# Turning the MLP half's activations with VectorE blocks and SBUF-to-SBUF transfers in place of TensorE transposes

## The diff under test

VectorE turns the 32x32 blocks of the whole tensor in place of the 128x128 transposes (one instruction over 128 x 1024, into `blocks`). Sixteen transfers from SBUF to SBUF, issued by the SP queue, then bring each block to its quadrant of partitions: x1 goes back into `x1`, x2 into `x2_turned`. The split reads from SBUF: that of x1 stays on ScalarE (high) and VectorE (low), that of x2 is wholly on VectorE. TensorE still transposes x1 of sequences 0 and 1 and x2 of sequences 0 and 15; the other fourteen of each take the new way. `blocks` serves both tensors, so each block turn waits until the transfers of the turn before it have landed.

```diff
+        def blocks_of(source, result):
+            return nc.vector.transpose(result.rearrange("p (b t r) -> p t b r", b=D // Q, t=T),
+                                       source[:].rearrange("p t (b s) -> p t b s", s=Q))
+        def turned_part(turned, q, j):
+            return (turned[j * Q:(j + 1) * Q].rearrange("p a b -> p (a b)").rearrange("p (c q n) -> p c q n", c=C,
+                                                                                    q=P // Q)[:, :, q],
+                    blocks[q * Q:(q + 1) * Q].rearrange("p (c j n) -> p c j n", c=C, j=P // Q)[:, :, j])
+        def by_token(turned, c):
+            return turned[:].rearrange("p a b -> p (a b)")[:, c * N:(c + 1) * N].rearrange(
+                "p (q t r) -> p t q r", t=T, r=Q)
 # SP queue
+            def turn_x2(i):
+                sp.wait_ge(blocks2_done, i)
+                for j in range(P // Q):
+                    for q in range(P // Q):
+                        sp.dma_start(*turned_part(x2_turned, q, j)).then_inc(s_turned2, 16)
             def mlp_step(i, ahead):
+                if exists(i, 1) and (ahead or i == S - 2):
+                    turn_x2(i)
                 if ahead:
                     load_x(i + 2)
+                    sp.wait_ge(blocks1_done, i + 1)
+                    for j in range(P // Q):
+                        for q in range(P // Q):
+                            sp.dma_start(*turned_part(x1, q, j)).then_inc(s_turned1, 16)
 # ScalarE
+            def split_x1(j):
+                act.wait_ge(s_turned1, TURN * (j - 1))
+                for c in range(C):
+                    nc.scalar.activation(in_order(x1T[0][:, c]), by_token(x1, c), ACT.Copy).then_inc(x1h_done, 1)
...
-                split(i, x2Tp, x2h_done, x2T)
+                if not exists(i, 1):
+                    split(0, x2Tp, x2h_done, x2T)
+                elif not front:
+                    split(1, x2Tp, x2h_done, x2T)
...
                 if ahead:
-                    split(i + 2, x1Tp, x1h_done, x1T)
+                    split_x1(i + 2)
                 if ahead:
-                    act.wait_ge(x2Tp, 2 * (i + 1))
+                    if exists(i, 1):
+                        act.wait_ge(blocks2_done, i)
+                    else:
+                        act.wait_ge(x2Tp, 2)
                     act.wait_ge(x2b_done, i + 1)
                     normalise(LN_R, i + 1, r2, x2)
 # VectorE
+            def x1_blocks_of(j):
+                dve.wait_ge(x1_done, T * (j + 1))
+                if exists(j, 3):
+                    dve.wait_ge(s_turned2, TURN * (j - 2))
+                blocks_of(x1, blocks[:]).then_inc(blocks1_done, 1)
+            def x2_blocks_of(j):
+                dve.wait_ge(x2_done, T * (j + 1))
+                dve.wait_ge(s_turned1, TURN * j)
+                blocks_of(x2, blocks[:]).then_inc(blocks2_done, 1)
+            def split_x2(j):
+                dve.wait_ge(s_turned2, TURN * j)
+                for c in range(C):
+                    nc.vector.tensor_copy(in_order(x2T[0][:, c]), by_token(x2_turned, c)).then_inc(x2h_done, 1)
+                for c in range(C):
+                    dve.wait_ge(x2h_done, 2 * j + c + 1)
+                    nc.vector.tensor_tensor(in_order(x2T[1][:, c]), by_token(x2_turned, c),
+                                            in_order(x2T[0][:, c].bitcast(F32)), ALU.subtract).then_inc(x2l_done, 1)
...
                 aggregate(LN_R, j)
+                if ahead and exists(j, 1):
+                    low_x1(j + 1)
...
-                    split(i, x2h_done, x2l_done, x2T)
+                    if exists(i, 1):
+                        split_x2(i)
+                    else:
+                        split(0, x2h_done, x2l_done, x2T)
                     for m in range(HEAD - 1, M):
                         gelu_low(i + 1, m)
...
                     if front and m == M - 2:
                         mlp_tile(i + 1, 0)
+                        if ahead:
+                            x1_blocks_of(i + 2)
...
                 ffn_output(i, 0)
-                if not ahead:
+                if ahead:
+                    x2_blocks_of(i + 1)
+                else:
                     split(S - 1, x2h_done, x2l_done, x2T)
                 ffn_output(i, 1)
 # TensorE
-                    if t == (2 if exists(j, 1) else 3) and ahead:
-                        pe.wait_ge(x1_done, T * (j + 2))
+                    if not exists(j, 1) and t == 3:
+                        pe.wait_ge(x1_done, T * 2)
                         transposes(x1, x1Tp)
...
-                    pe.wait_ge(x2_done, T * (i + 1))
-                    transposes(x2, x2Tp)
+                    if not exists(i, 1):
+                        pe.wait_ge(x2_done, T)
+                        transposes(x2, x2Tp)
```

More of the change, by code:

```diff
@@ L29 @@
 HC = P // HD
+Q = 32
 VW = P + 2
@@ L171, in build @@
             x2_rstd = sb(ph, "x2_rstd", [P, T])
+            blocks = sb(ph, "blocks", [P, T * D])
+            x2_turned = sb(ph, "x2_turned", [P, T, D])
         pT = whole.enter_context(nc.psum_tensor("pT", [P, C, N], F32))
@@ L215, in build @@
             "last_x2b")
+        blocks1_done, blocks2_done, s_turned1, s_turned2 = sem(
+            "blocks1_done", "blocks2_done", "s_turned1", "s_turned2")
+        TURN = 16 * (P // Q) ** 2
         passes3 = [(0, 0), (0, 1), (1, 0)]
@@ L228, in last_high, with in_order @@
             return (uh_act, m // 2 + 1) if m % 2 == 0 else (uh_done, M * (S - 1) + m // 2 + 1)
+        def blocks_of(source, result):
[8 more added lines that the diff above has]
+                "p (q t r) -> p t q r", t=T, r=Q)
+        def in_order(part):
+            return part.rearrange("p (t q r) -> p t q r", t=T, r=Q)
         def rows_of(dram, j):
@@ L579, in norm_out @@
                 normalise(LN_Z, i - 1, z_sb, o_sb, tiles)
+            def split_x1(j):
+                act.wait_ge(s_turned1, TURN * (j - 1))
+                for c in range(C):
+                    nc.scalar.activation(in_order(x1T[0][:, c]), by_token(x1, c), ACT.Copy).then_inc(x1h_done, 1)
             def norm_x(j):
-                act.wait_ge(x1Tp, 2 * j)
+                if isinstance(j, int) and j <= 2:
+                    act.wait_ge(x1Tp, 2 * j)
+                else:
+                    act.wait_ge(x1l_done, 2 * j)
                 act.wait_ge(s_x, 16 * (j + 1))
@@ L894, in x_stats, with low_x1 @@
                 aggregate(LN_X, j)
+            def x1_blocks_of(j):
[7 more added lines that the diff above has]
+                blocks_of(x2, blocks[:]).then_inc(blocks2_done, 1)
+            def low_x1(j):
+                for c in range(C):
+                    dve.wait_ge(x1h_done, 2 * j + c + 1)
+                    nc.vector.tensor_tensor(in_order(x1T[1][:, c]), by_token(x1, c),
+                                            in_order(x1T[0][:, c].bitcast(F32)), ALU.subtract).then_inc(x1l_done, 1)
+            def split_x2(j):
+                dve.wait_ge(s_turned2, TURN * j)
+                for c in range(C):
+                    nc.vector.tensor_copy(in_order(x2T[0][:, c]), by_token(x2_turned, c)).then_inc(x2h_done, 1)
+                for c in range(C):
+                    dve.wait_ge(x2h_done, 2 * j + c + 1)
+                    nc.vector.tensor_tensor(in_order(x2T[1][:, c]), by_token(x2_turned, c),
+                                            in_order(x2T[0][:, c].bitcast(F32)), ALU.subtract).then_inc(x2l_done, 1)
             def mlp_tile(j, t):
@@ L913, in mlp_output @@
                         stats(LN_R, j, r2, (0, 1))
-                        if ahead:
-                            split(j + 1, x1h_done, x1l_done, x1T)
+                        if not exists(j, 1):
+                            split(1, x1h_done, x1l_done, x1T)
                     if t >= 2:
@@ L933, in last_x2_normalise @@
                 if t == 0:
-                    dve.wait_ge(x2Tp, 2 * (S - 1))
+                    dve.wait_ge(blocks2_done, S - 2)
                     dve.wait_ge(x2b_done, S - 1)
@@ L1173, in mlp_up, with mlp_down @@
                               lambda a, w, c: x1T[a][:, c], C).then_inc(h_mm, 1)
-            def mlp_down(j, ahead):
+            def mlp_down(j):
                 pe.wait_ge(hh_done, M * (j + 1))
@@ L1285, in mlp_step @@
                     return
-                mlp_down(i + 1, ahead)
+                mlp_down(i + 1)
                 if ahead:
@@ L1310, in _ @@
             out_projection(S - 1, pS, pA, o_mm)
-            mlp_down(0, True)
+            mlp_down(0)
             mlp_step(0, True, True)
```

## What the kernel has to compute

```python
xn  = layer_norm(src, g1, be1)
x   = src + linear_attention(xn)             # 16 heads, elu + 1 features
h   = gelu(layer_norm(x, g2, be2) @ w1 + b1)    # 256 -> 1024
r2  = src + (x + h @ w2 + b2)                # 1024 -> 256
x2  = layernorm(r2)
u   = relu(x2 @ ternary(W1).T + fb1)         # 256 -> 1024
out = layernorm(x2 + u @ ternary(W2).T + fb2)
```

## Where the time went without the edit

| | before |
|---|---|
| median of 3 runs | 916.14 us (914.99 to 916.27) |
| the profiled execution's own time | 916.12 us |
| its span in the profile | 914.1 us |
| granted TensorE clock, mean | 0.997 |
| TensorE (PE) busy | 897.2 us, 98% |
| VectorE (DVE) busy | 681.0 us, 75% |
| ScalarE (ACT) busy | 537.2 us, 59% |
| GpSimd (POOL) busy | 263.3 us, 29% |
| transfers moved | 48.38 MB in 16158 packets |

### Its profile

The page is one execution under the profiler, slowest core; times in us unless marked ns, Lnnn a source line. Parts: engine busy times, 40 slices in busy tenths (PEclk is TensorE's granted clock), DMA queues, the critical chain, the costliest instruction groups (busy, mean ns, idle before and its releaser), DMA issues.

```text
span 914.1 us, 16036 instructions
## 1 busy us (share of the span) xinstructions
PE 897.2 (98%) x5358; PEld 793.0 (87%) x5358; DVE 681.0 (75%) x1699; ACT 537.2 (59%) x961; POOL 263.3 (29%) x253
## 2 busy tenths in 40 slices
PE   6999999999999999999999999999999999999997
PEld 4898898989988888989888898888989889898896
DVE  6878877879997685876857677586776867768576
ACT  4665656566547466574755748457484664847634
POOL 3235231221330224143141432404224042340421
PEclk9999999999999999999999999999999999999999
DMA  8211121121111101101011011101101011010001
GB/s 285 73 71 69 47 72 66 46 92 47 70 70 47 47 24 47 47 23 69 23 46 46 23 49 43 46 26 43 46 23 69 23 46 46 23 69 23 24 24 47
DMA packets 16158, 48.38 MB, mean 53 GB/s; under 512 B 1664, under 2 KB 5120, under 8 KB 16128
## 3 DMA queue, kind: packets, MB, share of 16 engines
q1 hardware_dynamic: 15712, 47.20, 14.7%
q10 hardware_dynamic: 416, 0.80, 0.2%
HBM read 31.21 MB, written 16.78 MB: 53 GB/s over the span
## 4 chain that ended last, share of the span: by engine, by line
PE 95%; DVE 3%; DMA 1%; ACT 1%; issue 0%; POOLq 0%; POOL 0%; ACTq 0%; DVEq 0%
PE pH L1050 34%; PE pO L1191 13%; PE pO L1230 13%; PE pH L1210 12%; PE pO L1196 7%; PE pT L1042 6%; PE pO L1089 3%; PE pO L1050 3%; PE pT L1114 2%; PE pH L1114 2%; DVE kf L682 1%; DMA qkv_raw<-qkv_w_dram 1%; DVE uT_l L969 0%; PE pO L1130 0%; DVE fq L787 0%
## 5 line engine op out<-in xcount | busy, mean ns | idle before, releaser
L262 POOL TENSOR_TENSOR rstd<-veps,half 128x4 f32<-128x4 f32 x62 | 68.1, 1098 | 575.9 <-DVE veps L255 575.9
L888 DVE TENSOR_TENSOR hT_l<-pH,hT_h 128x512 fp32r<-128x512 f32 x128 | 88.3, 690 | 68.0 <-ACT hT_h L573 67.6
L1191 PE MATMUL pO<-w_hl,hT_h 128*128 128x512 f32 x512 | 134.7, 395 | 0.0
L568 ACT ACTIVATE pH<-pH,b1c 128x512 f32<-128x512 f32 x128 | 84.7, 662 | 59.6 <-PE pH L1050 52.0
L1191 PEld LDWEIGHTS pO<-w_hl,hT_h 128*128 128x128 f32 x512 | 92.1, 189 | 15.9
L459 ACT ACTIVATE x<-r,nmr,rstd 128x256 f32<-128x256 f32 x60 | 31.2, 592 | 121.0 <-POOL nmr L264 121.0
L606 ACT ACTIVATE u_sb<-pH,cols 128x512 f32<-128x512 f32 x128 | 86.9, 689 | 24.2 <-PE pH L1210 24.2
L969 DVE TENSOR_TENSOR uT_l<-u_sb,uT_h 128x512 fp32r<-128x512 f32 x128 | 88.5, 692 | 5.9 <-ACT uT_h L610 1.7
L1050 PE MATMUL pH<-x1T_h,w_h 128*128 128x512 f32 x256 | 80.6, 396 | 0.0
L573 ACT ACTIVATE hT_h<-pH 128x512 fp32r<-128x512 f32 x128 | 77.1, 602 | 3.5
L1050 PE MATMUL pH<-x1T_l,w_h 128*128 128x512 f32 x256 | 79.1, 390 | 0.0
(11 more groups left out here) (150 smaller groups left out, 1908.6 us busy)
## 6 DMA issues: line engine op xcount, KB each, us to landing
src_sb<-src_dram SPq DMA_DIRECT2D x16, 512.0 KB, 3.3
x_dram<-x_sb SPq DMA_DIRECT2D x16, 512.0 KB, 2.6
x_in<-x_dram SPq DMA_DIRECT2D x16, 512.0 KB, 3.3
r_sb<-src_dram SPq DMA_DIRECT2D x16, 512.0 KB, 3.4
out_dram<-o_sb SPq DMA_DIRECT2D x15, 512.0 KB, 2.7
w_raw<-w_dram SPq DMA_DIRECT2D x2, 1024.0 KB, 8.7
f_raw<-fw_dram SPq DMA_DIRECT2D x2, 1024.0 KB, 8.0
qkv_raw<-qkv_w_dram ACTq DMA_DIRECT2D x1, 768.0 KB, 6.3
```

What stands on the lines that cost most here:

```text
L262: nc.gpsimd.tensor_tensor(rstd[n][:], veps[n][:], half4[:], ALU.pow).then_inc(scale_done[n], 1)
L568: nc.scalar.activation(pH[:, m % 4], pH[:, m % 4], ACT.Gelu, bias=b1c[:, m:m + 1]).then_inc(g_done, 1)
L888: nc.vector.tensor_tensor(hT[1][:, m], pH[:, m % 4], hT[0][:, m].bitcast(F32), ALU.subtract).then_inc(hl_done, 1)
L1191: return nc.tensor.matmul(pO[:, t % 2], hT[0][:, m, t * P:(t + 1) * P], w2_hl[:, m], start=m == 0, stop=m == M - 1)
```

## A guess before measuring

TensorE bounded the second half before; afterwards a ring of both turns would. Its terms sum to 38.4 us, 39.1 with handovers: 0.4 us a step above before, times 13, about +5 us, giving 921 us, range 898 to 950.

## Measured

Run time went up by 7.5%.

| | before | after |
|---|---|---|
| median | 916.20 us (914.99 to 917.01, 4 runs) | 984.74 us (983.41 to 985.24, 4 runs) |
| ratio, 95% interval | | 1.0747 (1.0728 to 1.0766) |
| span of the profiled execution | | 982.6 us |
| granted TensorE clock, mean | | 0.977 |

The account below looks back on a forecast made before the run.

Parts of the forecast that it names:

- What would leave TensorE: Transposes of x1 and x2 on TensorE: at most 28 x 1.0 = 28 us leave, and the step could fall to 36.7 us.
- The loop: Per step, the turns of x1 and x2 by blocks and transfers join into a ring of about 39.1 us, handovers included.
- the forecast's terms were 2.1 + 8.6 + 0.9: On VectorE after x2's split: three low parts 2.1 us, stretch from the moments of x to the tile 8.6, first tile 0.9.
- the transfers, 9.3 us a tensor: SP queue: sixteen issues 0.46 us apart take 7.4 us, plus 1.7 us landing and a little for short rows.
- the forecast step: One step of the ring: terms of 38.4 us plus some seven handovers of about 0.1 us make 39.1 us.
- the other terms: Ring pieces besides transfers, including block turns 1.3 us each, x1 split 1.1, normalisation 2.1, x2 split 2.4, low parts 2.1.
- the split of x2: On VectorE after the second sixteen transfers: about 2.4 us, with two casts of 0.42 us.
- The other side: Transfers issue in 0.40 us each, ring closes in about 37.2 us, step near 37.6 us, ending at 902 us; faster 0.41.

## Looking back

### Why the prediction was wrong in size, and right in direction and mechanism

The change is 68.5 us slower (984.7 against 916.2 us) because the SP queue pays about 0.64 us for each of 32 small transfers per step, and the two series of sixteen stand one behind the other in a loop that is longer than TensorE's work: 42.2 us a step, and 43.8 where TensorE's clock falls in it, against 38.7 before. Two runs show it. With eight transfers in each series, half of each tensor left unturned and VectorE's work untouched, the kernel took 894.9 us. With all 32 kept but the loop opened, by letting x2 be normalised and block-turned ahead of x1's split, into memory of its own, it took 930.0 us. The forecast was 921 us, 898 to 950; its direction was a near call, with a chance of 0.52 for slower and 0.41 for faster.

**What would leave TensorE.** The forecast said 28 turns of 1.0 us, a step of 36.7 us if nothing waited. That held to within 0.5 us: with eight transfers a series a step was 37.2 us.

**The loop.** The forecast described it: blocks of x1, sixteen transfers, ScalarE's split of x1 and normalisation of x2, blocks of x2, sixteen transfers, split, and on to the next first tile of the down-product. The chain after the change runs in this order. What joins the two series is not the queue as such: between them the SP queue stood idle for 4.6 us (610.68 to 615.31) until the blocks of x2 were turned. One leg differs: behind the split of x2 the forecast went on through VectorE's own work (low parts, moments) to the first tile. That tile in fact waits for TensorE's ternary product, by 1.80 us in a step in which TensorE's clock fell; in a step in which it did not, both ways are nearly as long, and VectorE was idle 0.18 us before the tile (597.25). In such a step the leg from the end of the split to the next block turn was 11.4 us (586.64 to 598.05), where the forecast's terms were 2.1 + 8.6 + 0.9 = 11.6.

**The term that failed: the transfers, 9.3 us a tensor.** It came from 0.46 us between issues of the first loads of the program. That is one of the shorter spacings there: those eight loads start 0.45 to 0.65 us apart, the last two as follows.

```profile
3.64 0.62 SPq L281 DMA_DIRECT2D out_raw<-out_w_dram  x1
4.29 0.49 SPq L282 DMA_DIRECT2D w_raw<-w_dram  x1
```

The turns' issues last 0.60 us with 0.04 between them, and from the first issue to the work on what landed it was 11.5 us (599.32 to 610.79, and 615.31 to 626.85). Two turns make 2 x 2.2 = 4.4 us a step; the forecast step was 39.1 us and 39.1 + 4.4 = 43.5, the measured mean 43.6. That the two meet so closely is luck, as the part on the clock below shows. Sixteen transfers of half the rows still took 590 ns an issue (597 with all), and that kernel 971.4 us: between these sizes the price is by transfer.

The Trainium skill, in "DMA: Bandwidth & Descriptors", section "Issuing engines are not separate DMA queues", calls the time that a sequencer needs to start a transfer usually small beside the transfer. Here a single issue was 0.60 us beside 1.9 us from issue to landing, and the issues of a series of sixteen were 10.2 us; the measurement decides.

**A cost the forecast left out, and terms too large by as much.** A step in which TensorE's clock did not slow the ternary product was 42.2 us, not 43.5: the other terms were 1.3 us too long together (the split of x2 alone took 2.0 us, 626.85 to 628.81, where 2.4 stood). What filled the gap is that clock. In ten of the fourteen steps with turned x2 the first part of the ternary product ran at a lower granted clock, in most of them right behind waits of 2.2 us in the up-product and 2.5 us for x2, and the product took 9.1 to 10.4 us where it takes 7.5. By windows, the first 4 us of that product in three steps (columns: stretch, length, busy time and count of each engine, granted clock, DMA share, GB/s):

```profile
586.90:590.90 4.00, 4.00 (x18) 3.31 (x19) 3.90 (x14) 2.14 (x4) 0.17 (x1) 1.00 0.00 0
629.10:633.10 4.00, 4.00 (x11) 3.14 (x12) 3.90 (x14) 1.29 (x2) 0.18 (x1) 0.57 0.00 0
672.90:676.90 4.00, 4.00 (x12) 3.15 (x13) 3.90 (x14) 1.37 (x2) 0.16 (x1) 0.62 0.00 0
```

A share of 0.57 is mostly the lower level of 1.2 GHz. The length of the waits does not settle when it falls: the product at 586.9, at 1.00, stood behind waits of 2.16 and 2.50 us. In two other steps (457.1 and 890.3) the clock fell earlier, in the up-product (0.60 and 0.57 over 4 us), and there it cost no time, because the wait for x2 became as much shorter (1.0 and 0.9 us). Ten products that are 1.6 to 2.9 us longer make about 17 of the 68.5 us. With the loop opened TensorE's wait for x2 was 0.36 us, no product was longer, and the kernel took 930.0 us where 2.6 us off each of thirteen steps would have left 951.

**The other side.** The forecast's case for a faster kernel supposed issues of 0.40 us and ended at 902 us. With half the issues (and half of each tensor unturned) it came out near that, at 894.9 us; the issues were simply not that cheap. The range ended at 950 us, which by the forecast's own loop is an issue of about 0.53 us ((950 - 921) / 13 steps / 32 issues above 0.46); no row of an SBUF-to-SBUF transfer was there to go by.

**What stays open.** Each tensor alone by transfers cost 32.9 us (x1) and 36.2 us (x2), which adds to the whole by chance or not: with x2 alone TensorE waits 2.5 us a step for it, but with x1 alone, which I expected to be harmless, the residual's load slips behind the sixteen issues and GpSimd's late adds hold VectorE up for 2.2 us. With x1 alone and the residual loaded from ScalarE's queue, that meeting moved onto the low part of x1 and the kernel took 982.1 us, so the first meeting's price was not isolated. In the full change the same meeting is there (2.32 us on VectorE, TensorE idle 2.15) but x2 comes later still; that it is hidden behind x2 is argued from the trace, not tried. With the loop opened VectorE was still held as long (2.26 us), and TensorE lost 0.66 us by it. What makes an issue 0.60 us here, and what decides in which steps the clock falls, was not tried either.

### What to carry to other kernels

Price a series of small transfers by its count: take the issue time of the same kind of transfer, times the number, plus one landing, and put it on the path from producer to consumer. When two such latencies are put into one software-pipelined step, look for the shared buffer, queue or program order that chains them into a loop, and compare the loop with the step; a bottleneck engine's saving is worth nothing if the loop is longer. Opening such a loop by reordering is worth trying before anything is made cheaper: here it gave back about 55 of 68 us with every transfer kept.

### What the runs showed of the hardware

Some VectorE operations whose operands lie in SBUF were held until a GpSimd add over SBUF had ended. After the change, in the timeline:

```profile
614.18 2.42 POOL L441 TENSOR_TENSOR r_sb<-r_sb,x_in 128x1024 f32<-128x1024 f32 x1 [4.89 <-DMA r_sb<-src_dram]
...
615.89 0.75 DVE L703 BATCH_NORM_STATS2 bn<-z_sb 128x6 f32<-128x256 f32 x2
...
616.76 2.41 POOL L444 TENSOR_TENSOR r_sb<-r_sb,row_b 128x1024 f32<-128x1024 f32 x1 [0.16 <-POOL r_sb L441]
616.88 2.32 DVE L274 TENSOR_SCALAR nmean<-pair 128x4 f32<-128x4 f32 x1
...
620.75 0.73 PE L1147 MATMUL pH<-x1T_h,w_h 128*128 128x512 f32 x2 [2.15 <-DVE hT_l L946]
```

The operation on 128x4 numbers takes 0.17 us elsewhere; here it ended at 619.20, with the add (616.76 + 2.41 = 619.17). Not every one is held: the moments of z, which read one tensor in SBUF, ran beside the other add (614.18 to 616.60) at their usual 0.75 us for two, and so did the sum that reads PSUM (615.21, 0.65 us). The block turn began at 614.05, ahead of that add, and was not delayed; no row shows one that began during an add. The Trainium skill has a rule for this in "SBUF — State Buffer", section "Who interferes with whom": a VectorE instruction with two SBUF inputs contends with a GpSimd instruction that reads SBUF, and so does one in a two-port mode, whichever issues second waiting for the whole of the other; one with a single SBUF input outside these modes does not contend. The rows agree for the moments of z and for the low part below, which has two inputs; the operation held here has one, and no row shows its mode. The change brings more operations with two inputs in SBUF: the low parts of x1 and x2 read SBUF where they read PSUM before. In the run with x1 alone and the residual loaded from ScalarE's queue, where GpSimd's adds met the low part of x1, it took 4.12 us instead of 1.29.
